# A language-model layer on one core: four of the sixteen weight values decoded two at a time, and the last part of dt finished later

## The chip, the cores and the metric

The kernel runs on one core of one Trainium2 chip. The metric is the device time of one execution in microseconds (us). A core has TensorE (PE, matrix multiplications and transposes into PSUM; PEld is its weight load), VectorE (DVE), ScalarE (ACT, one function per element, `scale*x + bias` for free), GpSimd (POOL) and SyncE (SP, which only issues DMA transfers here). Each engine runs its own instructions in the order in which they stand, and waits on semaphores for the others.

## The reference, cut to what matters

4096 token numbers (2 sequences of 2048, 168 different tokens) go through one layer:

```
h   = softmax(table, axis=1)[x]                      # 512 channels
xn  = rms_norm(layernorm(h)) * norm_w
x_inner, z = split(xn @ in_proj_w.T)                 # 1024 channels each
xc  = silu(causal_conv_4_taps(x_inner) + conv_b)     # called u in the kernel
B, C, dt_in = split(xc @ x_proj_w.T)                 # 16 + 16 + 1 columns
dt  = softplus(dt_in * dt_w + dt_b)
h_t = exp(dt_t * A) * h_(t-1) + (dt_t * u_t) * B_t   # 1024 channels x 16 states
y_t = sum(h_t * C_t) + D * u_t
h  += (y * silu(z)) @ out_proj_w.T + layernorm(h)
W   = lut[idx]                                       # three weight matrices, 16 values
h  += down(silu(gate(layernorm(h))) * up(layernorm(h)))
```

The lines that matter here are `softplus` and `W = lut[idx]`. The three matrices of the last step (gate, up, down; 1376 x 512 each) are stored as indices 0 to 15 into a table `lut` of 16 values, and have to be decoded.

## The kernel before, in words

There are two stages after a short start. The **first stage** (to about 441 us) makes u, dt, B and C of all tokens and stores them in HBM, and decodes the weights beside it. The **scan stage** (the rest) loads them back in 16 chunks of 256 tokens and does the recurrence, the output projection and the last part. 

The first stage goes in 8 turns (`NA`) of 512 tokens, and a turn in 8 steps, one for each block of 128 channels; 64 steps in all (`STEPS`). In step s PE multiplies one-hot rows with the projected table (`gather`), ACT copies the result and makes the first tap of the convolution (`first_tap`, L963 and L964), DVE adds the three other taps (`conv`, L1246), ACT applies silu (L974) and PE adds the block into the 33 columns of B, C and dt (`x_proj`). Two rules tie the steps: `conv(s)` on DVE waits until silu has done step s-2, and `silu` of step s-2 stands in ACT's order behind `first_tap(s)`. SP stores u, B, C and dt.

dt comes once in a turn. After the last step of turn i the dt row is spread over the partitions (`spread_dt_row`, L809 on PE) in step 2 of the next turn. ACT makes eight absolute values (L1008) and eight relus (L1010), two of each in each of the steps 4 to 7; in the step after these (step 0 of the turn behind, after that step's silu) comes `soft_part`: a table load, two exponentials (L1018) and two logarithms (L1022) of 128x2048. DVE adds the halves (`add_soft_part`, L1237, two of 128x2048) behind step 1.

The weight matrices are decoded in pairs of 128x512 tiles, 16 pairs (`WP`), one pair in four steps from step 8 (`LEAD`) on. Before the change a pair has 16 items, one for each value v: DVE computes `(index == v) * lut[v]` for 128x1024 elements (L1229, TENSOR_SCALAR), and PE transposes it in eight blocks of 128x128 and adds it up in PSUM (L773). So four items stand in each step. The products go through a ring of three buffers (`RING`): DVE waits for PE's item three back. ACT copies a finished pair out of PSUM (L990). POOL does next to nothing in this stage: it moves three columns (L614, or a memset L612) after each `conv`. Items are left over for eight more steps after the 64th; this part is called the drain below.

In the scan stage every quad (4 states of one channel block, 128x1024) is a product on POOL (L691), four exponentials on ACT (L1140), a scan on DVE (L1313) and a product with C on DVE (L1326), then transposes on PE (L909). Quad 0 waits, before the change, for the end of everything that DVE and ACT do in the first stage. Four buffers hold POOL's products, and the second product waits for PE's last weight item.

## Time and profile before

| | before |
|---|---|
| time of three runs, us (median, lowest to highest) | 2426.84 (2425.1 to 2428.03) |
| the profiled execution: its own time, its span, us | 2427.11, 2425.3 |
| DVE busy, us (share of the span) | 2210.1 (91%) |
| PE busy | 2178.5 (90%) |
| POOL busy | 1780.6 (73%) |
| ACT busy | 1640.4 (68%) |
| chain that ended last | DVE 48%, issue 19%, PE 16%, POOL 10%, ACT 4% |

Busy shares are means over the two stages. In forty slices of the span PE shows 9 tenths and DVE 8 tenths through slices 2 to 7 (the first stage), and DVE 9 tenths in nearly every slice after that; POOL shows 0 or 1 tenth in the first stage and 9 behind it. A turn of the first stage takes 48.1 us: the logarithms of `soft_part` begin at 206.86 us in one turn and 48.1 us later in the next. In a row of the timeline the number behind the start is the duration of the group, and the bracket names how long the engine was idle ahead of it and what ended that.

### The profile page before, as it was taken

What the parts mean: (1) busy time and instruction counts of PE and PEld (TensorE: products, weight loads), DVE (VectorE), ACT (ScalarE), POOL (GpSimd) and SP (SyncE); (2) the same over time, 40 slices, a digit from 0 to 9 for tenths busy, and PEclk for the clock granted to TensorE, in tenths of its full rate; (3) what the DMA queues carried; (4) which work ended last, traced back from release to release, by engine and by line L of the source; (5) the groups of instructions that cost most, each with busy time, mean ns of one, the idle gap of its engine ahead of it and who ended that gap; (6) DMA issues with size and microseconds to landing.
All of it is one profiled execution on the core that took longest, in us unless ns stands there. A gap on an engine that the chain in (4) does not pass through costs nothing.

```text
span 2425.3 us, 33906 instructions
## 1 busy us (share of the span) xinstructions
PE 2178.5 (90%) x11323; PEld 1588.1 (65%) x11352; DVE 2210.1 (91%) x1783; ACT 1640.4 (68%) x4349; POOL 1780.6 (73%) x1631
## 2 busy tenths in 40 slices
PE   7999998657989898998989898989898989898999
PEld 3666666545757585757576767676666666676756
DVE  6888888999999999999999999999999999999940
ACT  3767875756767676767676767676767776776632
POOL 0111110568899999999999989899999999999932
PEclk9999999656999999999999999999999999999999
DMA  4333335213122222222121213131313131313000
GB/s 150 109 128 109 108 115 185 87 42 89 47 84 70 72 71 71 85 61 92 52 92 48 100 45 105 36 105 35 105 35 105 36 113 38 107 40 100 23 14 13
DMA packets 90452, 189.15 MB, mean 78 GB/s; under 512 B 12206, under 2 KB 45614, under 8 KB 90278
## 3 DMA queue, kind: packets, MB, share of 16 engines
q1 hardware_dynamic: 76454, 153.44, 19.2%
q0 software_dynamic: 9216, 25.17, 4.6%
q10 hardware_dynamic: 4608, 8.39, 0.9%
q8 instruction: 89, 1.46, 0.3%
q14 instruction: 85, 0.70, 0.1%
HBM read 143.47 MB, written 43.50 MB: 77 GB/s over the span
## 4 chain that ended last, share of the span: by engine, by line
DVE 48%; issue 19%; PE 16%; POOL 10%; ACT 4%; DMA 2%; DVEq 0%; POOLq 0%; SPq 0%; ACTq 0%
DVE psum L1313 38%; POOL work L691 7%; DVE work L1326 6%; PE psum L773 4%; PE psum L869 2%; PE psum L887 2%; PE psum L881 2%; DMA work<-token_r,work 1%; DVE work L1237 1%; PE psum L800 1%; PE psum L790 1%; ACT work L1018 1%; DVE work L1246 1%; PE psum L909 1%; POOL work L672 1%
## 5 line engine op out<-in xcount | busy, mean ns | idle before, releaser
L691 POOL TENSOR_TENSOR work<-work 128x1024 f32<-128x1024 f32 x512 | 1227.0, 2401 | 67.7 <-DVE psum L1313 35.5
L1313 DVE TENSOR_TENSOR_SCAN psum<-psum,work 128x1024 f32<-128x1024 f32 x512 | 1171.4, 2288 | 0.0
L1140 ACT ACTIVATE psum<-work,small 128x255 f32<-128x255 f32 x2048 | 845.8, 458 | 0.0
L909 PE MATMUL psum<-ident,work 128*128 128x128 f32 x4096 | 595.7, 293 | 200.1 <-DVE work L1326 200.0
L909 PEld LDWEIGHTS psum<-ident,work 128*128 128x128 f32 x4096 | 498.1, 150 | 385.2 <-DVE work L1326 231.7
L1326 DVE TENSOR_TENSOR work<-psum,work 128x1024 f32<-128x1024 f32 x512 | 625.4, 1221 | 43.5 <-DVE psum L1313 1.9
L881 PE MATMUL psum<-work,ffw 128*128 128x256 f32 x2816 | 650.1, 379 | 0.8 <-ACT work L1085 0.8
L881 PEld LDWEIGHTS psum<-work,ffw 128*128 128x128 f32 x2816 | 516.2, 190 | 67.2 <-issue 6.7
L1056 ACT ACTIVATE small<-psum 128x4 f32<-128x4 f32 x448 | 77.2, 172 | 444.4 <-DVE work L1326 443.4
L887 PE MATMUL psum<-ffw,work 128*128 128x512 f32 x704 | 323.4, 593 | 0.0
L773 PE MATMUL psum<-ident,work 128*128 128x128 f32 x2048 | 242.8, 278 | 22.8 <-DVE work L1229 22.8
L773 PEld LDWEIGHTS psum<-ident,work 128*128 128x128 f32 x2048 | 233.1, 144 | 41.8 <-DVE work L1229 30.4
L869 PE MATMUL psum<-outw,work 128*128 128x512 f32 x512 | 249.7, 624 | 0.0
L614 POOL COPY work<-work 128x3 f32<-128x3 f32 x48 | 45.4, 950 | 246.7 <-DVE work L1246 246.7
L1229 DVE TENSOR_SCALAR work<-work 128x1024 f32<-128x1024 int32 x256 | 189.7, 748 | 40.1 <-PE psum L773 37.3
L887 PEld LDWEIGHTS psum<-ffw,work 128*128 128x128 f32 x704 | 124.9, 190 | 113.9 <-issue 113.8
L672 POOL TENSOR_TENSOR work<-work 128x256 f32<-128x256 f32 x176 | 128.1, 728 | 69.8 <-ACT work L1094 68.3
L1246 DVE SCALAR_TENSOR_TENSOR work<-work 128x512 f32<-128x512 f32 x192 | 143.1, 746 | 22.3 <-ACT work L974 21.7
L869 PEld LDWEIGHTS psum<-outw,work 128*128 128x128 f32 x512 | 97.7, 206 | 87.9 <-issue 87.9
L1135 ACT ACTIVATE psum<-small 128x4 f32<-128x4 f32 x512 | 89.3, 174 | 83.2 <-DVE work L1326 62.8
L675 POOL TENSOR_TENSOR work<-work 128x256 f32<-128x256 f32 x176 | 127.9, 727 | 13.8
L702 POOL TENSOR_TENSOR work<-work,small 128x4 f32<-128x4 f32 x448 | 89.7, 200 | 65.1 <-POOL work L691 1.3
(108 smaller groups left out, 1594.0 us busy)
## 6 DMA issues: line engine op xcount, KB each, us to landing
work<-bc SPq DMA_DIRECT2D x128, 512.0 KB, 4.2
work<-chan SPq DMA_DIRECT2D x64, 512.0 KB, 3.5
chan<-work SPq DMA_DIRECT2D x32, 512.0 KB, 4.4
chan<-work SPq DMA_DIRECT2D x16, 1024.0 KB, 7.2
work<-widx SPq DMA_DIRECT2D x16, 512.0 KB, 3.6
out<-work ACTq DMA_DIRECT2D x32, 256.0 KB, 2.0
ffw<-in_wT SPq DMA_DIRECT2D x2, 2048.0 KB, 10.6
work<-ids_a SPq DMA_DIRECT2D x8, 256.0 KB, 3.5
```

The costliest lines, as they stand in the source:

```text
L672: nc.gpsimd.tensor_tensor(g[:, 0, :], g[:, 0, :], g[:, 1, :], ALU.mult).then_inc(gate_x_up, 1)
L691: ins = nc.gpsimd.tensor_tensor(dbu[at % ND], dtu[pair % 2][:, e % 2, :].rearrange("p (a t) -> p a t", a=1).broadcast_to([P, QN, TB]), b_r ...
L773: mm = nc.tensor.matmul(p_w[j % 2][:, P * c:P * c + P], prod[g % RING][:, P * c:P * c + P], ident[:], is_transpose=True, start=(v == 0 and ...
L869: mm = nc.tensor.matmul(bank, yg[:, e, tt], outw[:, e, :], start=(e == 0), stop=(e == ET - 1))
L881: mm = nc.tensor.matmul(bank[:, TB * m:TB * m + TB], ffw[:, OT * m + n, P * d:P * d + P], xn2t[:, d, :], start=(d == 0), stop=(d == DK - 1))
L887: mm = nc.tensor.matmul(bank, mid[:, o, P * n:P * n + P], ffw[:, 2 * OT + o, :], start=(o == 0), stop=(o == OT - 1))
L909: mm = nc.tensor.matmul(p_yt[:, e % 2, b2, :], hc[at % NG][:, i, P * b2:P * b2 + P], ident[:], is_transpose=True, start=(q % QP == 0 and i ...
L1140: nc.scalar.activation(hq[at % 2][:, i, 1:TB], tiles[pair % 2][:, e % 2, 0, 1:TB], ACT.Exp, scale=a_neg[:, n:n + 1]).then_inc(da_ready, 1)
L1229: nc.vector.tensor_scalar(prod[g % RING], widx_sb[j % 2], float(v), lut_sb[:, v:v + 1], ALU.is_equal, ALU.mult).then_inc(prod_ready, 1)
L1246: ins = nc.vector.scalar_tensor_tensor(out=(pre[s % 2] if m == 0 else src), in0=xin[:, e, m:m + TA], scalar=cw[:, e, m:m + 1], in1=src, op ...
L1313: nc.vector.tensor_tensor_scan(h, h, dbu[at % ND].rearrange("p i t -> p (i t)"), 0.0, ALU.mult, ALU.add).then_inc(scanned, 1)
L1326: nc.vector.tensor_tensor(hc[at % NG], hq[at % 2], c_rep[g], ALU.mult).then_inc(hc_ready, 1)
```

## The change

1. **Two values at a time.** The values 0, 8 and 1, 9 are taken together. For each pair of tiles POOL makes two tiles of bf16 from the index (`index_bits`): a copy of the index, the number 8 where the index is 8 or more and else 0 (`half_bit`), and the index less that. ACT makes two float tiles from `half_bit` (`two_values`): lut[0] or lut[8], and lut[1] or lut[9]. DVE computes `(index == k) * tile` with a SCALAR_TENSOR_TENSOR of 128x1024. A pair has 14 items then (12 old, 2 new), and a step 3 or 4 of them. The first new item is the first of a pair's first step, the second is the second of the pair's second step.
2. **Order of dt.** The absolute values stand ahead of the relus, `soft_part` one step earlier, the sum on DVE and the store of dt one step earlier.
3. **The last turn's dt.** `copy_weight_pair` of the last pair and the last `soft_part` move on ACT behind the decays of quads 0 and 1, and the last sum on DVE behind the scan of quad 3. SP loads and POOL waits are changed to suit.
4. **Places.** `hc`, `yg`, `h2`, `silu_z` and some of `b_rep` and `c_rep` get other places in SBUF.

```diff
-    return min(WP * LUTN, max(0, 4 * (s + 1 - LEAD)))
...
+    return min(WP * ITEMS, max(0, (s + 1 - LEAD) * ITEMS // 4))
+
+
+def item(g):
+
+    j, m = divmod(g, ITEMS)
+    if m in (0, 4):
+        return j, m, "two", m // 4
+    v = m + (1 if m < 4 else 0)
+    return j, m, "one", v if v < LUTN // 2 else v + 2
+
+
+def item_of_two(j, k):
+
+    return ITEMS * j + 4 * k
...
         ra = Region()
-        ra.at = 3072
+        tbuf = [ra.cut([2 * DM]) for _ in range(TK)]
+        half_bit, index = ra.cut([2 * DM], BF16), ra.cut([2 * DM], BF16)
...
                 if j >= 2:
-                    sp.wait_ge(prod_ready, LUTN * (j - 1))
+                    sp.wait_ge(prod_ready, ITEMS * (j - 1))
...
-                if i > 1 and e == 2:
+                if i > 1 and e == 1:
                     store_dt(i - 2)
             load_pair(WP - 1)
-            load_tile(0)
             sp.wait_ge(gathered, STEPS)
             load_b(0, 0)
             load_c(0, 0)
             load_c(0, 1)
             sp.wait_ge(conv_done, STEPS)
+            load_tile(0)
             load_b(0, 1)
-            load_b(0, 2)
+            store_dt(NA - 2)
+            sp.wait_ge(u_ready, STEPS)
             load_tile(1)
             store_u(NA - 1, 1)
-            store_dt(NA - 2)
             store_bc(NA - 1)
-            sp.wait_ge(prod_ready, LUTN * WP)
-            load_c(0, 2)
-            sp.wait_ge(dt_ready, 2 * NA)
+            for h in range(2):
+                sp.wait_ge(u_stored[h], 16 * TPC * NA)
+            sp.wait_ge(xp_done, STEPS)
             load_b(0, 3)
             load_c(0, 3)
+            sp.wait_ge(prod_ready, ITEMS * WP)
+            load_b(0, 2)
+            load_c(0, 2)
             store_dt(NA - 1)
...
+            def index_bits(j):
+                pool.wait_ge(widx_loaded[j % 2], 16 * (j // 2 + 1))
+                if j == 0:
+                    pool.wait_ge(z_banked, 4)
+                    pool.wait_ge(one_ready, LUTN)
+                else:
+                    pool.wait_ge(prod_ready, item_of_two(j - 1, TK - 1) + 1)
+                nc.gpsimd.tensor_copy(index, widx_sb[j % 2]).then_inc(bits_part, 1)
+                pool.wait_ge(bits_part, 2 * j + 1)
+                nc.gpsimd.tensor_scalar(half_bit, index, LUTN / 2.0, LUTN / 2.0, ALU.is_ge, ALU.mult
+                                        ).then_inc(bits_part, 1)
+                pool.wait_ge(bits_part, 2 * j + 2)
+                nc.gpsimd.tensor_tensor(index, index, half_bit, ALU.subtract).then_inc(bits_ready, 1)
...
-            for s in range(STEPS):
+            for s in range(STEPS + 2):
                 if s < STEPS - ET:
                     move_halo(s)
+                if s == 4:
+                    index_bits(0)
+                elif s > LEAD and (s - LEAD) % 4 == 1 and (s - LEAD) // 4 + 1 < WP:
+                    index_bits((s - LEAD) // 4 + 1)
...
-            def abs_and_relu(i, e):
+            def two_values(j, k):
+                if j == 0:
+                    act.wait_ge(lut_d_ready, 1)
+                    act.wait_ge(z_banked, 4)
+                if k == 0:
+                    act.wait_ge(bits_ready, j + 1)
+                if j > 0:
+                    act.wait_ge(prod_ready, item_of_two(j - 1, k) + 1)
+                nc.scalar.activation(tbuf[k], half_bit, ACT.Identity, scale=lut_d[:, k:k + 1],
+                                     bias=lut_sb[:, k:k + 1]).then_inc(t_ready, 1)
+
+            def absolute(i, e):
                 if e == 0:
                     act.wait_ge(dtrow_done, i + 1)
                     if i == 0:
-                        act.wait_ge(one_used, 1)
                         act.wait_ge(x_split, 4)
                     else:
-                        act.wait_ge(dt_stored, 16 * TPC * i)
+                        act.wait_ge(dt_ready, 2 * i)
                 nc.scalar.activation(soft[:, e, :], p_dt, ACT.Abs, scale=dtw[:, e:e + 1], bias=dtb[:, e:e + 1]
                                      ).then_inc(abs_done, 1)
+
+            def relu(i, e):
+                if e == 0:
+                    if i == 0:
+                        act.wait_ge(one_used, 1)
+                    else:
+                        act.wait_ge(dt_stored, 16 * TPC * i)
                 nc.scalar.activation(dt_sb[:, e, :], p_dt, ACT.Relu, scale=dtw[:, e:e + 1], bias=dtb[:, e:e + 1]
                                      ).then_inc(relu_ready, 1)
...
-                if p >= ET + 3 and (p - 3) % ET == 0:
-                    copy_bc((p - 3) // ET - 1)
-                if p >= ET + 4 and p % ET >= 4:
-                    for e in range(2 * (p % ET - 4), 2 * (p % ET - 4) + 2):
-                        abs_and_relu(p // ET - 1, e)
-                if p >= 2 * ET and p % ET == 0:
-                    soft_part(p // ET - 2)
+                for g in items_of(p):
+                    j, m, kind, k = item(g)
+                    if kind == "two":
+                        two_values(j, k)
+                i, part = p // ET - 1, p % ET
+                if i >= 0:
+                    if part == 3:
+                        copy_bc(i)
+                    elif part == 4:
+                        for e in range(5):
+                            absolute(i, e)
+                    elif part == 5:
+                        for e in range(5, ET):
+                            absolute(i, e)
+                        for e in range(2):
+                            relu(i, e)
+                    elif part == 6:
+                        for e in range(2, ET):
+                            relu(i, e)
+                    elif part == 7 and i < NA - 1:
+                        soft_part(i)
                 if p >= LEAD + 5 and (p - LEAD - 1) % 4 == 0:
                     copy_weight_pair((p - LEAD - 1) // 4 - 1)
-            copy_weight_pair(WP - 1)
+            act.wait_ge(acc_ready, STEPS)
+            act.wait_ge(ffw_ready, WP)
+
...
             for at in range(SLOTS):
+                if at == 2:
+                    copy_weight_pair(WP - 1)
+                    soft_part(NA - 1)
                 if at < QUADS * NB:
                     decays(at // QUADS, at % QUADS)
...
             def weight_item(g):
-                j, v = divmod(g, LUTN)
+                j, m, kind, v = item(g)
                 if g < RING:
                     dve.wait_ge(one_used, 1)
                 else:
                     dve.wait_ge(prod_used, g - RING + 1)
-                dve.wait_ge(widx_loaded[j % 2], 16 * (j // 2 + 1))
-                nc.vector.tensor_scalar(prod[g % RING], widx_sb[j % 2], float(v), lut_sb[:, v:v + 1], ALU.is_equal,
-                                        ALU.mult).then_inc(prod_ready, 1)
+                if kind == "two":
+                    dve.wait_ge(t_ready, TK * j + v + 1)
+                    dve.wait_ge(bits_ready, j + 1)
+                    nc.vector.scalar_tensor_tensor(out=prod[g % RING], in0=index, scalar=float(v), in1=tbuf[v],
+                                                   op0=ALU.is_equal, op1=ALU.mult).then_inc(prod_ready, 1)
+                else:
+                    dve.wait_ge(widx_loaded[j % 2], 16 * (j // 2 + 1))
+                    nc.vector.tensor_scalar(prod[g % RING], widx_sb[j % 2], float(v), lut_sb[:, v:v + 1], ALU.is_equal,
+                                            ALU.mult).then_inc(prod_ready, 1)
...
+            link(nc.vector.tensor_tensor(lut_d, lut_sb[:, LUTN // 2:LUTN], lut_sb[:, 0:LUTN // 2], ALU.subtract))
+            nc.vector.tensor_scalar(lut_d, lut_d, 2.0 / LUTN, None, ALU.mult).then_inc(lut_d_ready, 1)
...
-                if e == 1 and i >= 2:
+                if e == 0 and i >= 2:
                     add_soft_part(i - 2)
             for s in range(STEPS, STEPS + LEAD):
-                if s == STEPS + 1:
+                if s == STEPS:
                     add_soft_part(NA - 2)
                 for g in items_of(s):
                     weight_item(g)
-            add_soft_part(NA - 1)
...
             for at in range(SLOTS):
                 if at < QUADS * NB:
                     scan(at)
+                if at == 3:
+                    add_soft_part(NA - 1)
                 for name, c, n, piece in jobs(DVE_PLAN, at):
```

**ACT, around a soft part, before.** L1008 and L1010 are absolute value and relu, L963 and L964 the first tap of a step, L974 silu, L1018 and L1022 exponential and logarithm.

```order
L1008 ACTIVATE work<-psum,work 128x512
L1010 ACTIVATE work<-psum,work 128x512
L963 ACTIVATE work<-psum 128x512
L964 ACTIVATE work<-psum,work 128x512
L974 ACTIVATE work<-work 128x512
L1014 ACT_TABLE_LOAD
L1018 ACTIVATE work<-work 128x2048 x2
L1022 ACTIVATE work<-work 128x2048 x2
L963 ACTIVATE work<-psum 128x512
L964 ACTIVATE work<-psum,work 128x512
L974 ACT_TABLE_LOAD
L974 ACTIVATE work<-work 128x512
```

The soft part stands behind the first tap and silu of the turn's step 0. The first tap and silu of step 1 come next.

**ACT, the same place after the change.** L1071 is relu, L1007 and L1008 the first tap, L1018 silu, L1079 and L1083 exponential and logarithm, L1052 the tile of two values.

```order
L1071 ACTIVATE work<-psum,work 128x512 x6
L1007 ACTIVATE work<-psum 128x512
L1008 ACTIVATE work<-psum,work 128x512
L1018 ACTIVATE work<-work 128x512
L1075 ACT_TABLE_LOAD
L1079 ACTIVATE work<-work 128x2048 x2
L1083 ACTIVATE work<-work 128x2048 x2
L1007 ACTIVATE work<-psum 128x512
L1008 ACTIVATE work<-psum,work 128x512
L1018 ACT_TABLE_LOAD
L1018 ACTIVATE work<-work 128x512
L1052 ACTIVATE work<-work 128x1024
```

The soft part has moved ahead of the first tap and silu of step 0: the first tap behind it is that of step 0, and the first tap ahead of it that of step 7. The tile of two values stands behind that silu.

**DVE, step 0 and the sum, after the change.** L1333 is a tap, L1316 an old item, L1312 a new one, L1324 the sum of the soft part.

```order
L1333 SCALAR_TENSOR_TENSOR work<-work 128x512
L1312 SCALAR_TENSOR_TENSOR work<-work 128x1024
L1333 SCALAR_TENSOR_TENSOR work<-work 128x512
L1316 TENSOR_SCALAR work<-work 128x1024
L1333 SCALAR_TENSOR_TENSOR work<-work 128x512
L1316 TENSOR_SCALAR work<-work 128x1024
L1324 TENSOR_TENSOR work<-work 128x2048 x2
L1333 SCALAR_TENSOR_TENSOR work<-work 128x512
L1316 TENSOR_SCALAR work<-work 128x1024
L1333 SCALAR_TENSOR_TENSOR work<-work 128x512
L1312 SCALAR_TENSOR_TENSOR work<-work 128x1024
```

The new item is the first between the taps of step 0. The sum stands behind step 0; before the change it stands behind step 1.

**POOL in the first stage, after the change.** L652 moves three columns, L639, L641 and L644 are the copy, the half bit and the difference.

```order
L652 COPY work<-work 128x3 x5
L639 CAST work<-work 128x1024
L641 TENSOR_SCALAR work<-work 128x1024
L644 TENSOR_TENSOR work<-work 128x1024
L652 COPY work<-work 128x3 x5
L639 CAST work<-work 128x1024
L641 TENSOR_SCALAR work<-work 128x1024
L644 TENSOR_TENSOR work<-work 128x1024
```

Before the change the moves of columns stand alone there. Now three operations of 128x1024 stand behind every fourth of them.

## Rows read from the trace of the kernel before

**Rows 1.** Busy us by engine in three stretches: one turn, the drain, the scan stage.

```profile
core 0: us, PE busy (x) PEld busy (x) DVE busy (x) ACT busy (x) POOL busy (x), PEclk, DMA share, GB/s
202.10:250.20 48.10, 44.61 (x304) 32.23 (x307) 42.84 (x61) 37.04 (x50) 9.27 (x8) 1.00 0.36 117
395.30:441.60 46.30, 40.70 (x316) 35.83 (x314) 36.21 (x42) 30.40 (x31) 5.83 (x2) 0.93 0.47 167
700.00:2400.00 1700.00, 1574.87 (x7855) 1150.90 (x7854) 1587.18 (x1091) 1165.50 (x3429) 1507.83 (x1397) 0.97 0.22 67
```

**Rows 2.** The old item's group in the view of lines by shape, 155 to 300 us.

```profile
L1229 DVE TENSOR_SCALAR work<-work 128x1024 f32<-128x1024 int32 x97 | 71.8, 748 | 12.5 <-PE psum L773 12.5
```

**Rows 3.** Timeline of DVE (start us, us, engine line op), around one soft part's sum.

```profile
206.46 0.75 DVE L1229 TENSOR_SCALAR work<-work 128x1024 f32<-128x1024 int32 x1 [0.72 <-PE psum L773]
207.12 0.75 DVE L1246 SCALAR_TENSOR_TENSOR work<-work 128x512 f32<-128x512 f32 x1
...
213.75 0.75 DVE L1246 SCALAR_TENSOR_TENSOR work<-work 128x512 f32<-128x512 f32 x1 [1.09 <-ACT work L974]
...
218.40 4.49 DVE L1237 TENSOR_TENSOR work<-work 128x2048 f32<-128x2048 f32 x2
222.80 0.75 DVE L1246 SCALAR_TENSOR_TENSOR work<-work 128x512 f32<-128x512 f32 x1
```

**Rows 4.** Timeline of ACT over the same turn, and the next turn's first absolute value.

```profile
182.82 0.78 ACT L1008 ACTIVATE work<-psum,work 128x512 f32<-128x512 f32 x1 [4.09 <-PE psum L809]
...
189.79 1.08 ACT L990 ACTIVATE ffw<-psum 128x1024 f32<-128x1024 f32 x1
...
201.94 1.28 ACT L1014 ACT_TABLE_LOAD   x1
...
210.46 0.58 ACT L963 ACTIVATE work<-psum 128x512 f32<-128x512 f32 x1
...
211.72 1.28 ACT L974 ACT_TABLE_LOAD   x1
213.02 0.63 ACT L974 ACTIVATE work<-work 128x512 f32<-128x512 f32 x1
...
231.11 0.78 ACT L1008 ACTIVATE work<-psum,work 128x512 f32<-128x512 f32 x1 [4.24 <-DMA chan<-work]
```

**Rows 5.** POOL by line and shape up to 445 us, and one timeline row of it.

```profile
L596 POOL TENSOR_SCALAR_AFFINE_SELECT ident<-ident 128x128 f32<-128x128 f32 x1 | 0.3, 292 | 0.2 <-POOL work L594 0.2
L586 POOL MEMSET ident<- 128x128 f32 x1 | 0.2, 204 | 0.3 <-POOLq L1377 0.3
...
L587 POOL MEMSET small<- 128x1 f32 x1 | 0.1, 99 | 0.0
...
226.26 5.28 POOL L614 COPY work<-work 128x3 f32<-128x3 f32 x1 [8.39 <-DVE work L1246]
```

**Rows 6.** Timeline of the drain and of the change to the scan stage.

```profile
404.99 1.64 POOL L656 TENSOR_TENSOR work<-work 128x512 f32<-128x512 f32 x1 [53.62 <-DMA work<-chan]
...
405.40 7.71 DVE L1237 TENSOR_TENSOR work<-work 128x2048 f32<-128x2048 f32 x2
...
406.77 4.20 POOL L691 TENSOR_TENSOR work<-work 128x1024 f32<-128x1024 f32 x1
...
420.37 21.18 PE L773 MATMUL psum<-ident,work 128*128 128x128 f32 x192
...
441.63 2.34 POOL L691 TENSOR_TENSOR work<-work 128x1024 f32<-128x1024 f32 x1 [30.66 <-PE psum L773]
441.69 6.63 DVE L1237 TENSOR_TENSOR work<-work 128x2048 f32<-128x2048 f32 x2 [1.98 <-ACT work L1022]
...
444.29 1.66 ACT L1140 ACTIVATE psum<-work,small 128x255 f32<-128x255 f32 x4
...
448.25 2.28 DVE L1313 TENSOR_TENSOR_SCAN psum<-psum,work 128x1024 f32<-128x1024 f32 x1
...
462.34 2.29 DVE L1313 TENSOR_TENSOR_SCAN psum<-psum,work 128x1024 f32<-128x1024 f32 x1
```

51 lines of the change are left out of this document (30 added, 21 removed).

## The prediction

> **What bounds the kernel now.** I read the stretches first, then the groups by line in the first stage, then the timeline of one turn engine by engine, then the drain and the start of the scan stage. The scan stage is DVE's: 1587 of 1700 us busy [rows 1]. Nothing of the change alters its work per quad, so a gain or loss has to come from the first 460 us. In a turn of the first stage PE is busy 44.6 and DVE 42.8 of 48.1 us [rows 1], and no engine holds it alone. The reader is to see three sections in a turn. In the steps up to 0 PE sets the pace: DVE waits 0.72 us for the ring [rows 3], and over 97 items these waits come to 12.5 us [rows 2]. In step 1 ACT sets it: the tap at 213.75 waited 1.09 us for the silu that stands behind the soft part [rows 3, 4]. Then DVE alone works, with the sum of 4.49 us [rows 3]. So ACT is 77% busy and yet its burst, absolute values to soft part, is on the path once a turn. That burst is what decides here.
>
> **What goes away.** 32 of 256 PE items. 24 items (192 transposes) took 21.18 us, 0.88 each [rows 6]; a turn has four fewer, 3.5 us of PE. On DVE a pair loses four old items and gets two new ones. Instructions start 0.66 us apart where they last 0.75 (206.46 to 207.12 [rows 3]), so four cost 2.65. A two-input operation of 128x512 lasts 0.75 and one of 128x2048 about 2.28 (4.49 for two that overlap [rows 3]), 1.0 ns an element, so a new item of 1024 starts the next after 1.18; two are 2.36. At the other end they would run as the old items do, 0.66. I take 1.18: DVE keeps its load, less 0.3 us a pair.
>
> **ACT.** A tile of two values is 128x1024; the copy of that size lasts 1.08 [rows 4], about 1.0 from start to start. Four a turn raise ACT from 37.0 [rows 1] to 41 us, which alone would fit. The order is what costs. Before, from the first absolute value (182.82) to the soft part's table load (201.94) are 19.1 us; the last of these is the first tap and silu of step 0, 1.25 and 0.6 long by the later pair (210.46 to 211.72, and 213.02), 1.85 together. The soft part takes 8.5 (201.94 to 210.46) and a table load back 1.3 [rows 4]. After the change the soft part stands ahead of step 0's first tap and silu, so these are out at 19.1 - 1.85 + 1.0 (one new tile) + 8.5 + 1.25 + 1.3 + 0.6 = 29.7 us after the first absolute value, at 212.5 on the old clock. By DVE's wait for the silu two steps back, this silu is what the tap of step 0 needs (before, the first silu behind the soft part was the one for the tap of step 1). The tap of step 0 started at 207.12 and starts at 212.5 now, 5.4 later [rows 3]. From there: step 0 on DVE is three taps, two old items, one new one and 0.3 us of waiting for its tile, 4.8; the sum 4.4; step 1 three taps, three old items and a new one, 5.2. So step 2 begins at 226.9 instead of 222.80, 4.1 later. Step 2 has one item fewer, 0.7, up to the next turn's first absolute value, which stood 8.3 us behind [rows 3, 4]. A turn gets 3.4 us longer by ACT's order alone. The 5.4 is bounded by 0 (the absolute values begin earlier by as much, if PE's lag shrinks) and 6.5 (both tiles of a pair inside).
>
> That the store of dt no longer holds the absolute values (the 4.24 us of waiting at 231.11 [rows 4]) gives little: the spread row of that turn is there only just before.
>
> **POOL's three operations.** No row shows them. The difference has two inputs; such a product of 1024 took 2.34 [rows 6]. For one input there is the memset (128 elements 204 ns, one element 99, so 0.8 ns each) and the select (292 ns, 1.5 ns each) [rows 5]: 0.95 to 1.65 for 1024. I take 0.95 for the copy, 1.3 for the compare: 4.6 a pair; all like the memset 2.85, all like the product 7.0. The Trainium skill ("GPSIMD Engine Reference", the section on performance against the Vector engine) puts a one-input body at 1.03 cycles an element, which as an estimate is 0.88 us for each of the two and 4.1 a pair; no run here shows it.
>
> What matters is what they hold up. At 405.40 two DVE sums lasted 7.71 where they last 4.49 in a turn, 3.2 more, beside POOL products at 404.99 and 406.77; at 441.69 they lasted 6.63, 2.1 more, beside one POOL product of 2.34 [rows 3, 6]. So DVE loses 0.9 of POOL's time, one after the other. In the other direction a copy of three columns waited 5.28 us at 226.26, in the part where DVE ran without a gap [rows 5]. 0.9 of 4.6 is 4.2 a pair, 8.4 a turn. Half of it falls on DVE's slack in the ACT-bound section (29.7 us against four and a half steps of 4.6, 21 us), and costs nothing. The other half, for the pair that begins at step 4, is released behind step 1, so between the sum and the next absolute values. Bounds: 0 there, if it waits for a gap that DVE has anyway, and 4.2 + 1.3 if the tile of step 4, which stands on ACT ahead of the absolute values, waits for it. By the nearest row, the starved copy, POOL yields; I take 1.1.
>
> These rows show two-input sums of DVE only. The Trainium skill ("SBUF — State Buffer", the section on its two sides) has GpSimd and DVE share a port pair as an exclusive lock, for two-input operations and two-port modes alike. The rows on the sums agree, 3.2 and 2.1 us; that old items are held too, no row shows. By the rule the hold is 8.4 a turn, the third rival below.
>
> **Drain.** Seven soft parts stay in the first stage, so there are six full turns at 3.4 + 1.1 = 4.5: +27.0. The seventh is +5.4 up to step 64. From there (step 64 would begin four turns of 48.1 behind 207.12, at 399.5) to PE's last item at 441.55 [rows 6] was 42.0. Now DVE has 24 old items (15.9), four new (4.7), the sum (4.4), a POOL hold of 4.2, the 3.2 of POOL's first products, and 1.0 for the first tile: 33.4, and PE ends some 2 behind: 35.5. That is -6.5. If the holds hide it is -11, if two of them are exposed -3.
>
> **The last dt.** Before, PE's end at 441.55, then quad 0's scan at 448.25 and quad 4's at 462.34, 20.8 behind PE's end; ACT's soft part ran beside PE and cost nothing [rows 6]. After, quads 0 and 1 are scanned early, but on ACT the copy of the last pair waits for PE's end (1.0), then come the soft part with its load (8.5), then quad 2's decays (1.9: four exponentials of 1.66 together and a small copy [rows 6]): quad 2's scan starts 11.4 behind PE's end, quad 3's 3.5 later, then its 2.3, the sum with POOL beside it 4.4 to 6.6, the product 1.2: quad 4's scan at 22.8 to 25.0. The step meant to fill the wait gives it back: +3.3 (2.0 to 4.2; -4 at best, if ACT's part fits under quads 0 and 1). Cover that goes: PE's drain no longer hides the logarithms.
>
> The difference of the table values at the start and POOL's first bits: +0.3 (0 to 4). The new places and the SP order: nothing; the loads they move land ahead of quads 2 and 3, behind the 11.4.
>
> Sum against the execution's own 2427.11 (1.8 of it outside the span): +27.0 + 5.4 - 6.5 + 3.3 + 0.3 = +29.5, 2456.6. That execution lies 0.3 above the median of the runs, so 2456.
>
> **Rivals.**
> *PE's items are the gain (faster).* The 0.72 waits speak for it. The turn follows PE, -3.5; seven are -24.5, the drain another -3.5, the last dt +3.3: 2402. It needs the soft part off the path, and the 1.09 wait is against that: the slack in step 0 was 207.12 against a silu done at 201.94, 5.2 us, and the order takes away more than that.
> *POOL starves (slower still).* The copy of 5.28 us is for it: bits for step 4 late, DVE and ACT stand. Turn +3.4 + 5.5: six are +53.4, with the rest 2483. Decides from a first operation that waits over 5 us.
> *Only the lock.* ACT's order absorbed; DVE's 42.8 a turn [rows 1] less 0.6, and 8.4 held: 50.6 against 48.1. Six are +15.0, with drain and last dt 2439.
> *It cancels.* PE's 3.5 against half of ACT's: 2427.
>
> **Chances.** Forecast 0.54, POOL starves 0.12, only the lock 0.11, PE's gain 0.17, cancels 0.06. Two tenths of a percent, 4.9 us, is about what a measurement of this kernel tells from no change. Faster 0.18, same 0.06, slower 0.76. The forecast's own range, from its bounds (0 or 5.5 of hold, -11 in the drain, the 5.4 down to 3), is 2436 to 2482. Leaving out PE's gain (0.17), the range is 2416 to 2484.
>
> **What would show it.** Right: turns of about 52.6 us; each turn one DVE wait of 3 us or more for silu (L1018) or the tile (L1052) at step 0; the waits for PE of 0.72 mostly gone; quad 2's scan 11 us behind PE's end, waiting for ACT. POOL's three operations 4 to 5 us where DVE idles. Wrong: turns under 48, or DVE's waits still on PE: then ACT's burst did not bind and the time is under 2420. If ACT waits on the bits ahead of the absolute values, the second rival.

## The result and the profile after

The changed kernel takes 2469.75 us (median of 4 runs, 2462.17 to 2472.44) against 2425.98 (2425.1 to 2428.03) before, a ratio of 1.0172 with the interval 1.0155 to 1.0189: 44 us slower. The profiled execution took 2467.97 us with a span of 2466.1.

The scan stage is not where it went. DVE reads 1625 us busy of the same 1700 [rows 1: 1587] only because the program ends 41 us later, and the window holds less of its tail: in a window of 1700 us that begins 40.9 us later DVE is busy 1586.5 us, in 1091 instructions as before. The view of the windows, one turn and the scan stage:

```profile
core 0: us, PE busy (x) PEld busy (x) DVE busy (x) ACT busy (x) POOL busy (x), PEclk, DMA share, GB/s
198.10:251.20 53.10, 45.22 (x270) 30.55 (x275) 47.62 (x55) 41.56 (x54) 24.83 (x14) 0.94 0.32 106
700.00:2400.00 1700.00, 1567.87 (x7836) 1141.69 (x7835) 1625.49 (x1114) 1182.15 (x3486) 1534.03 (x1414) 0.96 0.23 70
```

One turn lasts 53.1 us here, against 48.1 [rows 1]. PE is busy 45.2, though it has four items fewer; its granted clock reads 0.94 where it was 1.00. DVE went from 42.8 to 47.6 and ACT from 37.0 to 41.6.

DVE's sum marks the turns. From row to row of the two timelines, in us (the sum stands behind step 1 before and behind step 0 after, so the first and the fourth line shift against each other; the drain, eight steps of weight items behind step 64, begins after the change with the seventh sum):

| stretch | before | after | rise |
|---|---|---|---|
| to the first sum | 121.23 | 124.17 | 2.9 |
| first to sixth sum, five turns | 242.76 | 268.22 | 25.5 |
| sixth to seventh sum | 41.41 | 45.20 | 3.8 |
| seventh sum to PE's end | 36.15 | 39.56 | 3.4 |
| PE's end to the scan of quad 4 | 20.79 | 25.70 | 4.9 |

The sum is 40.5 of the 40.9 us between the two profiled executions. A mean turn went from 48.55 to 53.64.

What fills a turn, in ACT's timeline (start us, us, engine line op; in brackets the idle time before and what ended it). Rows 4 show the same places before:

```profile
198.10 3.46 ACT L1062 ACTIVATE work<-psum,work 128x512 f32<-128x512 f32 x5 [2.08 <-PE psum L853]
...
216.01 1.28 ACT L1075 ACT_TABLE_LOAD   x1
...
225.78 1.28 ACT L1018 ACT_TABLE_LOAD   x1
227.08 0.63 ACT L1018 ACTIVATE work<-work 128x512 f32<-128x512 f32 x1
```

The first absolute value is at 198.10, the soft part's table load at 216.01, and the silu that DVE's step 0 needs at 227.08 (0.63 long), out 29.6 us behind the first absolute value. DVE's timeline beside it, to be held against rows 3:

```profile
209.65 2.19 DVE L1316 TENSOR_SCALAR work<-work 128x1024 f32<-128x1024 int32 x2
211.76 1.52 DVE L1333 SCALAR_TENSOR_TENSOR work<-work 128x512 f32<-128x512 f32 x1
...
214.53 1.34 DVE L1316 TENSOR_SCALAR work<-work 128x1024 f32<-128x1024 int32 x1
215.80 2.60 DVE L1333 SCALAR_TENSOR_TENSOR work<-work 128x512 f32<-128x512 f32 x1
...
224.56 0.75 DVE L1316 TENSOR_SCALAR work<-work 128x1024 f32<-128x1024 int32 x1 [1.52 <-PE psum L817]
227.81 0.75 DVE L1333 SCALAR_TENSOR_TENSOR work<-work 128x512 f32<-128x512 f32 x1 [2.49 <-ACT work L1018]
228.93 1.23 DVE L1312 SCALAR_TENSOR_TENSOR work<-work 128x1024 f32<-128x1024 bf16 x1 [0.37 <-ACT work L1052]
...
232.73 4.49 DVE L1324 TENSOR_TENSOR work<-work 128x2048 f32<-128x2048 f32 x2
```

The tap at 227.81 waited 2.49 us for that silu, behind a wait of 1.52 on PE (in the other five turns up to 400 us the wait for the silu is 3.92 to 4.62); the new item at 228.93 waited 0.37 for its tile. Ahead of that, two old items lasted 2.19 where two alone take 1.41 (0.66 and 0.75), a tap 1.52, an old item 1.34 and a tap 2.60, each 0.74 or 0.75 by itself. Beside them stand POOL's rows from 209.87 on. The three at 60 us are the shortest of their kind in this run; only the cast had DVE idle beside it, as six taps of DVE that began at 62.32 took 6.30 us where six take 4.1:

```profile
60.06 1.04 POOL L639 CAST work<-work 128x1024 bf16<-128x1024 int32 x1 [11.58 <-issue]
61.18 3.67 POOL L641 TENSOR_SCALAR work<-work 128x1024 bf16<-128x1024 bf16 x1
64.93 2.35 POOL L644 TENSOR_TENSOR work<-work 128x1024 bf16<-128x1024 bf16 x1
...
209.87 1.42 POOL L639 CAST work<-work 128x1024 bf16<-128x1024 int32 x1
211.38 3.95 POOL L641 TENSOR_SCALAR work<-work 128x1024 bf16<-128x1024 bf16 x1
215.42 2.44 POOL L644 TENSOR_TENSOR work<-work 128x1024 bf16<-128x1024 bf16 x1
```

Rows 5 had none of the three. Cast, compare and difference take 1.04, 3.67 and 2.35 at the shortest, and 1.4 to 1.6, 3.8 to 4.1 and 2.44 in the turns and the drain. The view of lines by shape, 100 to 400 us (busy us, mean ns | idle before), gives the means:

```profile
L1333 DVE SCALAR_TENSOR_TENSOR work<-work 128x512 f32<-128x512 f32 x133 | 127.8, 961 | 23.2 <-ACT work L1018 23.2
L1316 DVE TENSOR_SCALAR work<-work 128x1024 f32<-128x1024 int32 x132 | 107.3, 825 | 2.6 <-PE psum L817 2.6
...
L641 POOL TENSOR_SCALAR work<-work 128x1024 bf16<-128x1024 bf16 x11 | 44.9, 4085 | 1.0
...
L644 POOL TENSOR_TENSOR work<-work 128x1024 bf16<-128x1024 bf16 x11 | 26.9, 2441 | 0.9
...
L639 POOL CAST work<-work 128x1024 bf16<-128x1024 int32 x11 | 16.9, 1540 | 0.0
```

The old item's mean went from 748 [rows 2] to 825 ns and the tap's from 746 to 961. A turn has 24 of each, so DVE is held 1.8 + 5.2 = 7.0 us a turn, 3.5 a pair, of about 8.1 us of POOL's work. DVE's waits for PE, 12.5 us in 145 before [rows 2] and 28.5 in the 300 from 100 to 400, are down to 2.6 in the same 300, and six waits for the silu have gone from 6.7 to 23.2. PE now waits for DVE instead (view of waits, 100 to 400 us; total, times, longest), 42.7 us where it waited 16.1 in 13 waits before:

```profile
PE psum L817 <- DVE work L1316: 21.9, 35, 2.7
PE psum L817 <- DVE work L1312: 20.8, 11, 3.4
```

ACT waits for POOL's bits, too: in four of these turns the tile of step 4, which stands ahead of the absolute values, waited 1.31 to 2.12 us for the difference.

The drain and the start of the scan stage, against rows 6 (all engines, the rows that matter):

```profile
443.79 4.48 PE L817 MATMUL psum<-ident,work 128*128 128x128 f32 x24 [1.50 <-DVE work L1312]
...
450.05 3.80 POOL L641 TENSOR_SCALAR work<-work 128x1024 bf16<-128x1024 bf16 x1
450.31 4.08 DVE L1316 TENSOR_SCALAR work<-work 128x1024 f32<-128x1024 int32 x4 [1.25 <-PE psum L817]
...
453.93 2.44 POOL L644 TENSOR_TENSOR work<-work 128x1024 bf16<-128x1024 bf16 x1
455.00 7.02 DVE L1316 TENSOR_SCALAR work<-work 128x1024 f32<-128x1024 int32 x4 [0.61 <-PE psum L817]
...
456.40 1.24 ACT L1052 ACTIVATE work<-work 128x1024 f32<-128x1024 bf16 x1 [6.53 <-POOL work L644]
...
461.41 15.74 PE L817 MATMUL psum<-ident,work 128*128 128x128 f32 x128 [1.67 <-DVE work L1316]
...
478.24 1.28 ACT L1075 ACT_TABLE_LOAD   x1
...
488.80 2.30 DVE L1401 TENSOR_TENSOR_SCAN psum<-psum,work 128x1024 f32<-128x1024 f32 x1 [5.61 <-ACT psum L1218]
...
494.57 7.22 DVE L1324 TENSOR_TENSOR work<-work 128x2048 f32<-128x2048 f32 x2
...
502.85 2.28 DVE L1401 TENSOR_TENSOR_SCAN psum<-psum,work 128x1024 f32<-128x1024 f32 x1
```

POOL's bits for the last pair are made from 448.50 to 456.37. Two groups of four old items lasted 4.08 beside the compare, and 7.02 beside the difference and POOL's first two products (1.72 and 2.62 us at 456.33 and 458.19), where four alone take 2.74 (three starts 0.66 apart and a last of 0.75): 5.6 lost. ACT stood 6.53 us waiting for the bits. PE, behind a wait, took 4.48 for 24 transposes, 0.19 each, at a granted clock of 0.62 in this stretch, where 128 in a row took 0.12 at 0.90. PE ends at 477.15, ACT copies the last pair and turns to the soft part at 478.24, and quad 2's scan waits 5.61 us, to 488.80.

### The profile page after: what moved, and what is told of

Read it like the earlier page. It is cut to its first block, busy times and chain, and to the rows that moved or that the text cites. A ratio compares the mean times of both kernels' runs of the same rounds, so it can differ in the third digit from the quotient of the medians.

```text
span 2466.1 us, 33449 instructions
## 1 busy us (share of the span) xinstructions
PE 2179.4 (88%) x11067; PEld 1572.2 (64%) x11096; DVE 2256.0 (91%) x1753; ACT 1678.6 (68%) x4382; POOL 1922.0 (78%) x1679
## 4 chain that ended last, share of the span: by engine, by line
DVE 50%; issue 20%; POOL 11%; PE 9%; ACT 7%; DMA 2%; DVEq 0%; POOLq 0%; ACTq 0%; SPq 0%
DVE psum L1401 38%; POOL work L735 8%; DVE work L1414 6%; PE psum L817 2%; DVE work L1333 2%; DMA work<-token_r,work 2%; PE psum L925 2%; PE psum L931 2%; ACT work L1071 1%; DVE work L1324 1%; PE psum L913 1%; ACT work L1079 1%; ACT work L1062 1%; DVE work L1316 1%; ACT work L1083 1%
## 5 line engine op out<-in xcount | busy, mean ns | idle before, releaser
L953 PEld LDWEIGHTS psum<-ident,work 128*128 128x128 f32 x4096 | 498.2, 150 | 389.2 <-DVE work L1414 244.1
L817 PEld LDWEIGHTS psum<-ident,work 128*128 128x128 f32 x1792 | 216.9, 151 | 91.0 <-DVE work L1316 50.1
L1333 DVE SCALAR_TENSOR_TENSOR work<-work 128x512 f32<-128x512 f32 x192 | 179.7, 937 | 38.7 <-ACT work L1018 38.1
L652 POOL COPY work<-work 128x3 f32<-128x3 f32 x48 | 62.2, 1297 | 154.5 <-DVE work L1333 154.5
L1316 DVE TENSOR_SCALAR work<-work 128x1024 f32<-128x1024 int32 x192 | 161.0, 851 | 10.4 <-PE psum L817 9.5
```

The lines of the kernel that those rows point to most:

```text
L817: mm = nc.tensor.matmul(p_w[j % 2][:, P * c:P * c + P], prod[g % RING][:, P * c:P * c + P], ident[:], is_transpose=True, start=(m == 0 and ...
L953: mm = nc.tensor.matmul(p_yt[:, e % 2, b2, :], hc[at % NG][:, i, P * b2:P * b2 + P], ident[:], is_transpose=True, start=(q % QP == 0 and i ...
L1316: nc.vector.tensor_scalar(prod[g % RING], widx_sb[j % 2], float(v), lut_sb[:, v:v + 1], ALU.is_equal, ALU.mult).then_inc(prod_ready, 1)
L1333: ins = nc.vector.scalar_tensor_tensor(out=(pre[s % 2] if m == 0 else src), in0=xin[:, e, m:m + TA], scalar=cw[:, e, m:m + 1], in1=src, op ...
```

## Experiments

Twelve kernels. "Turn" is the mean of the five turns from the first to the sixth sum. The kernel before ran beside each with a median of 2427.5 to 2428.8.

| kernel | from | time, us | ratio, interval | turn, us |
|---|---|---|---|---|
| before | | 2426 to 2429 | 1 | 48.55 |
| after | | 2469.75 | 1.0172 (1.0155, 1.0189) | 53.64 |
| e1 soft part back | after | 2467.87 | 1.0167 (1.0150, 1.0184) | 53.92 |
| e2 bits once | after | 2454.72 | 1.0111 (1.0094, 1.0127) | 52.72 |
| e3 both | after | 2433.65 | 1.0025 (1.0015, 1.0035) | 49.69 |
| e4 last dt back | after | 2464.11 | 1.0144 (1.0127, 1.0161) | 53.87 |
| e5 POOL's operations alone | before | 2471.56 | 1.0179 (1.0162, 1.0196) | 54.18 |
| e6 compare alone | before | 2437.57 | 1.0037 (1.0023, 1.0051) | 50.83 |
| e7 soft part in step 2 | before | 2435.45 | 1.0028 (1.0017, 1.0039) | 49.92 |
| e8 bits on VectorE | after | 2479.74 | 1.0212 (1.0195, 1.0229) | 57.16 |
| e9 order alone | before | 2442.54 | 1.0059 (1.0042, 1.0076) | 51.21 |
| e10 sum in halves | before | 2412.55 | 0.9933 (0.9916, 0.9950) | 46.26 |
| e11 cast and difference | before | 2456.25 | 1.0113 (1.0096, 1.0130) | 53.33 |
| e12 items, sum in halves | e3 | 2419.24 | 0.9963 (0.9949, 0.9977) | 47.12 |

**e1, the soft part back where it was.**

```diff
-                    elif part == 7 and i < NA - 1:
-                        soft_part(i)
+                    elif part == 0 and 0 < i < NA:
+                        soft_part(i - 1)
...
-                if e == 0 and i >= 2:
+                if e == 1 and i >= 2:
                     add_soft_part(i - 2)
```

> The changed kernel, with the soft part on ACT, the sum on DVE and the store of dt back in their old steps (the absolute values stay ahead of the relus). Theory A (the order on ACT and POOL's hold both cost): the silu that the tap of step 0 needs is out before the soft part again, so the wait of 3.9 us a turn goes; what is left is DVE's own load of 42.2 us and the 7 us that POOL holds, so a turn goes from 53.1 to about 49.7, six turns and the drain give some -20: about 2449. Rival (POOL's hold is the whole loss, the wait for silu only fills time that the hold would take anyway): turns stay at 52 to 53, 2464 to 2470. Rival (the order is the whole loss): turns fall to 48 or under, 2435 or less.

Measured 2467.87, 2 us under the changed kernel and inside its spread; the turn stayed at 53.9. That is the time of the first rival, POOL's hold as the whole loss, which e2 below does not bear out. The order that the prediction took for the larger cause can be undone for nothing as long as POOL works. ACT's row only has another form: with one more first tap and silu and both tiles in it, it lasts 33.8 us from the first absolute value (197.70) to the silu (231.5), and DVE still waits for the silu six times, 22.9 us in all.

**e2, POOL's operations for the first pair only** (every pair then uses the first pair's bits, so the four values of the others are not decoded rightly).

```diff
-                elif s > LEAD and (s - LEAD) % 4 == 1 and (s - LEAD) // 4 + 1 < WP:
-                    index_bits((s - LEAD) // 4 + 1)
...
-                    act.wait_ge(bits_ready, j + 1)
+                    act.wait_ge(bits_ready, 1)
...
-                    dve.wait_ge(bits_ready, j + 1)
+                    dve.wait_ge(bits_ready, 1)
```

> The changed kernel, with POOL's three operations for the first pair alone; the other pairs use the first pair's bits, so the decoded weights are not those of the reference. ACT's and DVE's instructions are the same. Theory A: POOL's hold of 3.5 us a pair goes; half of it lies in the section in which ACT's burst sets the pace and gives nothing there, the other half and the wait of ACT for the bits (1.8 us) lies on the path: a turn goes from 53.1 to about 49.0, with the drain -28 to -32: about 2440. Rival (the hold is the whole loss): turns of 45 to 46 us, about 2415. Rival (POOL costs nothing): 2468.

Measured 2454.72: 15 of the 44 us gone, not 30. The tap has its old mean again, and the taps wait twice as long for ACT instead (lines by shape, 100 to 400 us; then one row of PE's timeline):

```profile
L1331 DVE SCALAR_TENSOR_TENSOR work<-work 128x512 f32<-128x512 f32 x137 | 102.1, 746 | 48.3 <-ACT work L1016 48.3
```

```profile
233.68 4.51 PE L815 MATMUL psum<-ident,work 128*128 128x128 f32 x24 [0.70 <-DVE work L1310]
...
239.97 2.79 PE L815 MATMUL psum<-ident,work 128*128 128x128 f32 x24
```

The hold is gone and 48.3 us of waiting for the silu stand where 23.2 stood: in each of six turns 7.0 us at step 0 and 1.1 at another step. DVE's waits for PE went from 2.6 to 11.7. So of the 7.0 us a turn that DVE was held, about 4.2 come back as waiting for the silu, some 1.6 as waiting for PE, and 0.9 leave the turn. PE does 24 transposes in 4.51 us (0.188 each, granted clock 0.62) where they take 2.79 (0.116, granted clock 1.00) in the next step: in the ten us before, PE had stood 3.45, 1.78 and 0.70 us. The granted clock of the window from 100 to 400 us is 0.91 against 0.98 before. The row of ACT is the limit by itself.

**e3, both.** The edits of e1 and e2 together.

> Both edits of the two kernels before in one: the soft part in its old step, and POOL's bits for the first pair alone (the decoded weights are not those of the reference). Theory A: neither cost is left and the saved PE items come through: the turn follows PE and DVE at 44.6 to 46 us, six turns -45, the drain -8: about 2415, under the kernel before. Rival (PE's items were never worth anything, DVE's load is what counts): turns of 48, about 2430.

Measured 2433.65 (10 runs), turn 49.69: 6 us slower than before, where a gain of 12 was expected. What is left of the change is the items and the tiles, with two of 16 PE items a pair fewer, the absolute values ahead of the relus, and the last dt's new place behind the first scans. The rows tell the last of these from the rest. PE ends with

```profile
424.26 16.81 PE L815 MATMUL psum<-ident,work 128*128 128x128 f32 x152 [0.65 <-DVE work L1314]
```

at 441.07, 0.5 us earlier than before (441.55 [rows 6]). Quad 4 is scanned at 466.73, 25.7 us behind that where it was 20.8. So the 4.4 us between the two profiled spans are the last dt's place (+4.9) and not the items. Up to PE's end the items with their tiles come out even: the first sum is 3.7 us later and five turns last 5.7 longer, and 9.8 us are regained between the sixth sum and PE's end, where PE is busy 7.0 us less than before (62.3 against 69.3).

**e4, the last soft part ahead of the scan stage again.**

```diff
-                    elif part == 7 and i < NA - 1:
+                    elif part == 7:
                         soft_part(i)
...
             act.wait_ge(ffw_ready, WP)
+            copy_weight_pair(WP - 1)
...
-                if at == 2:
-                    copy_weight_pair(WP - 1)
-                    soft_part(NA - 1)
```

> The changed kernel, with the last turn's soft part, the copy of the last weight pair and the last sum ahead of the scan stage again; all else as changed. Theory A: the move costs 4.9 us (the scan of quad 4 starts 25.7 us behind PE's end and 20.8 in the kernel before); undone it gives 0 to -5, 2464 to 2469, less than 4.9 because in the changed kernel ACT waits 6.5 us for POOL's last bits and the logarithms no longer end with PE. Rival (the move is a gain that the stage ahead hides): +3 to +6, 2472 to 2475.

Measured 2464.11, 5.6 below the changed kernel (3.9 between the spans). Quad 4 is scanned 20.7 us behind PE's end, as before (20.8), not 25.7. The step that was to fill the wait cost about 5 us.

**e5, the kernel before with POOL's three operations a pair, results unused.**

```diff
+            def index_bits(j):
+                pool.wait_ge(widx_loaded[j % 2], 16 * (j // 2 + 1))
...
+                    pool.wait_ge(prod_ready, LUTN * (j - 1) + 6)
+                nc.gpsimd.tensor_copy(index, widx_sb[j % 2]).then_inc(bits_part, 1)
+                pool.wait_ge(bits_part, 3 * j + 1)
+                nc.gpsimd.tensor_scalar(half_bit, index, LUTN / 2.0, LUTN / 2.0, ALU.is_ge, ALU.mult
+                                        ).then_inc(bits_part, 1)
+                pool.wait_ge(bits_part, 3 * j + 2)
+                nc.gpsimd.tensor_tensor(index, index, half_bit, ALU.subtract).then_inc(bits_part, 1)
```

> The kernel before, and beside it POOL's three operations for each pair at the places of the changed kernel, with results that nothing reads. Theory A: DVE loses 3.4 us a pair while the copy and the difference run, half of it in the steps in which it would wait for PE; the other half lies behind ACT's burst: a turn goes from 48.1 to 50.5 to 51.5, in all +17 to +25, 2445 to 2452. Rival (what POOL holds fits in DVE's waits of 5 us a turn): +0 to +5, 2427 to 2432. Rival (POOL starves, nothing waits for it here): 2427.

Measured 2471.56: 43 us, all that the whole change costs, and far over the 17 to 25 that I expected. DVE's lines by shape, then all engines around one sum:

```profile
L1252 DVE TENSOR_SCALAR work<-work 128x1024 f32<-128x1024 int32 x180 | 152.4, 855 | 23.4 <-PE psum L796 23.3
L1269 DVE SCALAR_TENSOR_TENSOR work<-work 128x512 f32<-128x512 f32 x135 | 115.0, 852 | 0.8 <-ACT work L997 0.8
```

```profile
235.91 5.97 POOL L620 CAST work<-work 128x1024 bf16<-128x1024 int32 x1
...
236.50 4.49 DVE L1260 TENSOR_TENSOR work<-work 128x2048 f32<-128x2048 f32 x2
...
243.92 6.63 PE L796 MATMUL psum<-ident,work 128*128 128x128 f32 x32 [3.60 <-DVE work L1252]
```

Tap and old item both went from 0.75 to 0.85 us in the mean. The cast began at 235.91, ahead of the sum, and ended only behind it (5.97 us). PE waited 3.60 us behind the sum, and its 32 transposes then took 6.63 us, 0.21 each, where 192 in a row take 0.11 each [rows 6]. By these means DVE's old items and taps are held 6.0 us a turn (32 and 24 of them), and the sum another 0.6 (2586 ns against 2284); the turn grew 5.6. So most of the hold was not absorbed: much of it came behind the sum, where PE's ring was already empty (PE waited 2.39 us there in the kernel before), and PE's next 32 transposes ran at a granted clock of 0.56, so that it did not catch up.

**e6, the compare alone**, the cast for the first pair only. Its edit is e5's without the third operation and with the first one under `if j == 0`.

> The kernel before, with POOL's copy for the first pair alone and the compare (the longest of the three, 3.7 to 4.1 us) for each pair; nothing reads the results. By the rows of the changed kernel, in which DVE's instructions beside the compare keep nearly their length and those beside the copy and the difference lose 1.6 and 1.9 us: +0 to +4, 2427 to 2431. Rival (DVE is held for as long as POOL works, whatever the operation): 3.7 us a pair as above, +17 to +25, 2445 to 2452.

Measured 2437.57, +9. Every second compare stands beside the sum and takes double:

```profile
199.05 4.05 POOL L621 TENSOR_SCALAR work<-work 128x1024 bf16<-128x1024 bf16 x1
...
221.24 8.42 POOL L621 TENSOR_SCALAR work<-work 128x1024 bf16<-128x1024 bf16 x1
```

Where nothing starves it, it takes 4.04. DVE loses 2.6 us a turn by the means (788 and 801 ns against 748 and 746); in its timeline a tap lasts 1.52 at the start of each compare and an old item 1.35 at its end, and between them both keep their 0.74. The 2.6 are a little more than the 2.3 that the turn grew. Between the theory (0 to 4) and the rival (17 to 25); nearer the theory.

**e7, the soft part in step 2** of the kernel before, the sum behind step 3, the absolute values ahead of the relus.

```diff
-                if p >= 2 * ET and p % ET == 0:
+                if p >= 2 * ET and p % ET == (2 if p < STEPS else 0):
                     soft_part(p // ET - 2)
...
-                if e == 1 and i >= 2:
+                if e == 3 and i >= 2:
                     add_soft_part(i - 2)
```

> The kernel before, with the soft part two steps later (step 2 of the next turn, where ACT waits anyway), the sum on DVE behind step 3, the store of dt behind it, and the absolute values ahead of the relus. Theory A (ACT's burst is on the path once a turn already in the kernel before): the wait of 1.1 us for silu goes, a turn 48.1 to 47.0, -5 to -8: about 2420. Rival (PE and DVE take it up): 2425 to 2429. Rival (the sum holds up the next absolute values): +5 or more.

Measured 2435.45, 7 slower, where a gain was expected; it is the case of the second rival. The next turn's absolute values overwrite what the sum still has to read, so they wait for it. The view of waits (100 to 400 us; total, times, longest):

```profile
ACT work L1007 <- DVE work L1256: 47.2, 6, 7.9
```

**e8, the changed kernel with the two bit operations on VectorE**, e7's soft part and e4's end.

```diff
+                nc.vector.tensor_scalar(half_bit, widx_sb[j % 2], LUTN / 2.0, LUTN / 2.0, ALU.is_ge, ALU.mult
+                                        ).then_inc(bits_ready, 1)
...
+                nc.vector.tensor_scalar(w, w, LUTN // 2 - 1, None, ALU.bitwise_and).then_inc(bits_part, 1)
```

> The changed kernel with four edits: DVE makes the half bit (a TENSOR_SCALAR of the index) and, behind a pair's last old item, the lower three bits of the index in place, so POOL does nothing more than before and the two new items stand last in a pair; the soft part in step 2 of the next turn as in e7; and the last turn's dt ahead of the scan stage again. DVE's load is 42.8 - 0.6 + 2.6 = 44.8 a turn, PE's 41.1 and the 3 that it waits behind the sum. Theory A: neither burst nor hold is left on the path, the turn is 45 to 46 us, -15 to -20 with the drain: 2407 to 2412, faster than both kernels. Rival (ACT, 41.5 us of work in 45, sets the pace by its bursts all the same): turns of 48 or more, 2427 or above.

The two new items stand last in a pair here. Measured 2479.74, the slowest. It has the soft part at the place that e7 shows to be wrong:

```profile
ACT work L1045 <- DVE work L1325: 56.0, 5, 11.7
```

Five waits of some 11 us, one a turn, are more than anything the bits could give. It tells nothing against bits on VectorE (0.69 us an operation there), only against that place.

**e9, the changed kernel's order alone**, on the kernel before.

```diff
-                if p >= 2 * ET and p % ET == 0:
-                    soft_part(p // ET - 2)
...
+                    elif part == 7:
+                        soft_part(i)
...
-                if e == 1 and i >= 2:
+                if e == 0 and i >= 2:
                     add_soft_part(i - 2)
```

> The kernel before with the changed kernel's order around the soft part and nothing else of the change: the eight absolute values ahead of the relus, the logarithms one step earlier (behind step 7's first tap), VectorE's sum behind step 0, the store of dt one step earlier, the last turn's too. 16 values a pair as before, nothing on GpSimd, no tiles on ScalarE. Theory of the prediction (ScalarE's order alone lengthens the turn, because the silu that step 0 needs now stands behind absolute values, relus and logarithms in one row: 29.7 us after the first absolute value with two tiles in it, so some 27.5 without them, 5.4 more to the tap): the turn goes from 48.1 to between 49.5 and 51.5, the time to 2435 to 2448, and VectorE waits 2 to 4 us a turn for that silu. Rival A (the order costs nothing without GpSimd's hold and the tiles, since the next kernel with both parts taken out gained all back): 2422 to 2430. Rival B (the order is the whole of what was left, +27, when GpSimd's three operations were made only once): about 2450, turn 52.

Measured 2442.54, turn 51.2, as the theory had it. DVE's tap waits for the silu 4.2 us a turn:

```profile
L1262 DVE SCALAR_TENSOR_TENSOR work<-work 128x512 f32<-128x512 f32 x140 | 104.3, 745 | 25.1 <-ACT work L974 25.1
```

**e10, the sum in halves**, on the kernel before.

```diff
-                if e == 1 and i >= 2:
-                    add_soft_part(i - 2)
+                if e in (1, 2) and i >= 2:
+                    add_soft_part(i - 2, (e - 1,))
```

with the absolute values ahead of the relus, the relus in steps 5 to 7 and the store of dt one step later.

> The kernel before; the absolute values stand ahead of the relus (the relus end one step later), the logarithms stay where they were, and VectorE's sum of 4.5 us is cut into its two halves of 2.25, the second one step later, the store of dt one step later too. In the kernel before TensorE waits 2.39 + 0.23 + 0.23 us a turn behind that sum, and works 45.2 of 48.1 us otherwise. Theory (the ring of three tiles covers 2.25 us but not 4.5): the waits go, turn 48.1 to 45.5 to 46.5, time 2408 to 2416. Rival A (VectorE has no slack, so that TensorE's wait only moves to the second half): 2424 to 2428. Rival B (the later relus and store delay the absolute values of the next turn, as in the run with the soft part in step 2): 2430 to 2437.

Measured 2412.55, ratio 0.9933 (0.9916 to 0.9950): faster than both kernels. The window of one turn, and DVE's and PE's rows behind the first half:

```profile
214.25:260.51 46.26, 44.86 (x305) 32.26 (x307) 42.77 (x61) 37.05 (x49) 12.16 (x8) 1.00 0.38 121
```

```profile
214.25 2.29 DVE L1256 TENSOR_TENSOR work<-work 128x2048 f32<-128x2048 f32 x1
...
217.92 1.09 PE L773 MATMUL psum<-ident,work 128*128 128x128 f32 x8 [0.18 <-DVE work L1248]
```

PE's wait behind the sum, 2.39 us in the kernel before at 224.26, is 0.18. PE is busy 44.86 of 46.26 at the full granted clock, so this version stands at PE's limit. From 100 to 400 us PE's waits for DVE fell from 16.1 to 3.9 us, while DVE's six waits for the silu stayed (6.7 and 6.6). That fits the cut of the sum as the cause. But the absolute values, which waited 15.3 us for the store of dt before and do so no more, were moved in the same kernel, and no run has the one without the other.

**e11, the cast and the difference without the compare**, on the kernel before; e5's edit without the second operation.

> The kernel before, with two of GpSimd's three operations for each pair, the cast of the indices and the difference; the compare is left out, and nothing uses the results. With all three the time rose by 43 us, with the compare (and no cast) by 9. Theory (the hold on VectorE decides, and the cast and the difference make it: 1.6 and 1.9 us of 3.4 a pair in the changed kernel's rows): +30 to +38, 2457 to 2466. Rival A (the length of GpSimd's stretch decides, 7.1 us with all three and 3.4 here; the compare's share is not additive): +10 to +20, 2437 to 2447. Rival B (hold counted by itself, half of it hidden under TensorE's work: 3.4 a pair, 6.8 a turn, half of it on the path, seven turns): +24, about 2450.

Measured 2456.25, +27.5: just under the theory's range, 3.5 over rival B's forecast. A sum between the two operations:

```profile
230.44 1.56 POOL L621 CAST work<-work 128x1024 bf16<-128x1024 int32 x1
...
231.02 7.25 DVE L1258 TENSOR_TENSOR work<-work 128x2048 f32<-128x2048 f32 x2
232.08 4.04 POOL L623 TENSOR_TENSOR work<-work 128x1024 bf16<-128x1024 bf16 x1
```

7.25 us where it lasts 4.49; the difference took 4.04 instead of 2.35. With e6's +9 that makes 36.5 of e5's 43; the remaining 7 are not accounted for.

**e12, e3 with the sum in halves.** The edits of e3 and e10.

> The kernel that had both parts taken out (GpSimd's operations only for the first pair, whose bits every pair then uses, so the four values decoded two at a time are not the right ones; the soft part a step later again), which took 2433.7 us, with VectorE's sum cut in two halves one step apart, the relus spread over one step more, and the store of dt one step later. So it has the two-at-a-time items and ScalarE's tiles, without GpSimd's hold and with the order that took 16 us off the kernel before (2412.6). Theory (the two items fewer a pair, 3.5 us of TensorE a turn, were always a gain, and only what stood around the sum hid it): turn about 44, 2400 to 2408. Rival (ScalarE's row from the first absolute value to the silu, 33 us with two more tiles and one more step in it, sets the turn and not the sum): turn 47 or more, 2420 to 2434.

Measured 2419.24, turn 47.1, the rival's case, its time 1 us under the rival's range. DVE's row at the end of ACT's:

```profile
215.21 0.75 DVE L1334 SCALAR_TENSOR_TENSOR work<-work 128x512 f32<-128x512 f32 x1 [4.55 <-ACT work L1016]
```

This wait comes once a turn; in e10 it is 1.09. Two tiles (1.23 each) stand in ACT's row, and DVE, with 0.6 us less to do, comes to the tap earlier. The time is 6.7 us over e10's, as e3's is 6 over the kernel before, and here too none of it lies ahead of PE's end: that is 427.69 in e12 and 428.61 in e10, and quad 4 is scanned 25.7 us behind it, where it is 18.7 in e10. It is the last dt's place again (7.0 against e10's order), and the items and tiles bring PE's end 0.9 earlier, with a turn 0.9 longer.

**What follows.** Against the kernel before, in us: order +14 (e9), POOL's operations +43 (e5), items with tiles and the last dt's place +6 (e3, nearly all of it the last dt's place). Together they would be +63; the change is +42 to +44. From the other end: POOL's operations taken out give 15 (e2), the order taken out 2 (e1), both 36 (e3). So there are two limits around the sum, ACT's row up to the silu and DVE's held work behind the sum that starves PE, and each by itself makes a turn of 51 to 54 us. Taking out one shows the other. The corner with order and POOL but the old items was not run.

## Why the prediction came out right, and where it did not

The prediction was 2456 with its own range to 2482, slower at 0.76; the time is 2469.75, 14 above the point and inside the range. The direction and most of the size stood. Point by point:

- *The stage.* Right: 40.5 of 40.9 us lie ahead of quad 4's scan.
- *ACT's row is 29.7 us.* Right to a tenth: 227.71 less 198.10 is 29.6. *The turn is 3.4 longer by ACT's order alone.* Right as a price: e9, with two tiles fewer, has 51.21 against 48.55, +2.7. Wrong as the cause that decides: with POOL's operations there, undoing it gives 2 us (e1). The two delays are in part the same time. The terms of the 29.7 add up to 29.9.
- *The tap at step 0, 5.4 later, one wait of 3 us or more each turn.* Six waits, 23.2 us, 3.9 in the mean. Right in five of the six; the one in the turn shown is 2.49. *The 0.72 waits mostly gone*: 2.6 us in 300 where 28.5 stood. Right.
- *PE's items are no gain here.* Right for the turns: with -3.5 us of PE a turn they are 1.1 us longer in e3 than before and 0.9 longer in e12 than in e10. Not so behind them: in e3 the seventh sum to PE's end lasts 29.6 us where it lasted 36.2. The slip of PE's clock, 0.94 in a turn [rows 1: 1.00], was not in the sum; PE's busy time rose by 0.6 where 3.5 were to go.
- *POOL's three operations, 4.6 us a pair.* Missed: 7.1 at the shortest and 8.1 in the turns. The mis-sized term is the compare, taken at 1.3 and measured at 3.67 to 4.1; the cast was taken at 0.95 (1.04) and the difference at 2.34 (2.35). By the Trainium skill ("GPSIMD Engine Reference", the section on performance against the Vector engine), a one-input body at 1.03 cycles an element would be 0.88 us, as an estimate; the cast's 1.04 agrees roughly; this compare, with two operations on bf16, takes four times that (3.67).
- *DVE loses 0.9 of POOL's time.* Missed in the other direction: it loses 3.5 of 8.1, 0.43. The 0.9 rested on two rows, of which only one shows it (2.1 of 2.34 us); in the other, 3.2 us were lost beside 5.84 of POOL's work, 0.55. Two errors nearly cancel by luck: 3.5 a pair measured, 4.2 predicted. It is held beside the cast (+0.8), at the start and the end of the compare (+0.8, +0.6) and beside the difference (+1.9); in the middle of the compare it keeps its 0.74. The old items, of which no row spoke, are held too. The Trainium skill ("SBUF — State Buffer", the section on its two sides) has the two engines share a port pair as an exclusive lock, held for the whole instruction. The tap beside the difference agrees, 2.60 where it takes 0.74; the compare's middle does not: from 213.2 to 214.5 an old item and a tap keep their 0.74 while it runs, and the measurement decides.
- *Of the hold 1.1 a turn reach the path (0 to 5.5).* In the presence of the other parts that is what e2 shows: 53.64 - 52.72 = 0.9. The reason given, half of the hold hidden in DVE's slack while ACT's row sets the pace, is borne out there: 4.2 of the 7.0 us come back as waiting for the silu when the hold goes. What it missed is that this holds only as long as ACT's row is the longer one. On the kernel before, the same operations add 5.6 a turn (e5), the upper bound; DVE's waits for silu and PE gave way by only 5.9 and 5.2 us in 300 there.
- *Turn 52.6.* 53.64 in the mean, five turns 5 us too few in the sum.
- *The drain, -6.5.* Missed. I had step 64 at 432 us and PE's end 35.5 behind it; it is 437.59 and 39.56. 5.4 of the difference come from the turns, 4.0 from here. The holds were not the miss (5.6 us on eight items, where 4.2 and 3.2 were taken). What had no term are DVE's waits for PE: six, 0.27 to 1.25 us and 4.3 in all, since PE waits, too, and then runs at a lower clock (0.62 granted from 443.79 on, for 4.48 us). Without POOL's operations (e2) the same stretch lasts 35.65, 3.9 less.
- *The last dt, +3.3.* The mechanism is right: quad 2's scan is 11.65 behind PE's end (predicted 11.4), waiting for ACT. The size is 4.9, since the sum between quads 3 and 4, taken at up to 6.6, lasted 7.22 beside POOL's products. e4 gives it back.

5.4 in the turns, 4.0 in the drain and 1.6 in the last dt are 11.0 of the 11.4 us between the predicted 2456.6 and the profiled 2467.97.

*The rivals.* That PE's items are the gain (2402) is refuted by e3 and e12. That only the lock remains (2439) is refuted by the wait for the silu, 3.9 us a turn, and that it all cancels (2427) by the time. That POOL starves (2483) lies as near to the measured time as the forecast does, 13 us above it. Its first sign, a first operation that waits over 5 us, is absent: no cast of the changed kernel lasts over 1.57, as it is asked for behind the sum (241.66, sum at 232.73); in e1 and e5, with the order of before, the cast begins ahead of the sum and lasts 5.97. Its other sign is there in small: ACT waits for the bits ahead of the absolute values, 1.31 to 2.12 us in four turns where the rival had 5.5 in each, and 6.53 in the drain. e2 bounds what hold and wait together cost a turn: 0.9. The lower end of the forecast's own range, 2436, is not what its bounds give: taken together (no hold, -11 in the drain, 3 for the 5.4 in seven turns) they give 2428.

Of my expectations those for e1, e2 and e3 missed since I priced parts as if their times add, and e3's also left out the last dt's place; e5's took half of the hold as hidden where only a part was. e7 and e8 missed for another reason, the tile of soft that the sum still reads, and e12's since ACT's row sets its turn.

## What to carry over

When two delays meet the same idle time, price each alone and both together before adding them: here +14 and +43 and +6 made +42 to +44, and taking out the one I thought larger gave 2. An operation moved to GpSimd costs VectorE its hold, and what that costs depends on what is starved behind it; ask where the ring is empty, which here was behind one sum of 4.5 us. Cutting that sum in two, half of it a step later, with the absolute values moved ahead of the relus, was worth 16 us; removing an eighth of TensorE's items moved PE's end by 0.5 to 0.9. And before an experiment's rest is given to one part, count what else it still holds: e3's +6 looks like the price of the items and is that of the last dt's place.

## What the runs showed of the hardware

A GpSimd tensor_scalar with two operations (is_ge, mult) on 128x1024 bf16 takes 3.67 us at the shortest, 3.5 times the cast of the same tile (1.04), and VectorE works on beside its middle; a subtract of two bf16 tiles takes 2.35, as a product of two f32 tiles does (2.34 [rows 6]). Beside VectorE's sum either side can lose: GpSimd in e6 (8.42 us for the compare where it takes 4.04) and e5 (5.97 for the cast, the sum 4.49), both in e11 (sum 7.25, difference 4.04), VectorE in rows 6 (7.71). Beside its single operations it is VectorE (0.74 to 1.52 and 2.60). After PE had stood 3.60 us (e5), its transposes took 0.21 us each (32 in 6.63) at a granted clock of 0.56, between its two levels of 1.2 and 2.4 GHz and near the lower; after waits of 3.45, 1.78 and 0.70 (e2) they took 0.19 (24 in 4.51) at 0.62, against 0.11 at 1.00 [rows 6]. In the kernel before, after 2.39 us, eight took 1.09, 0.14 each. So a starved PE can lose more than the wait.
